# Weight halves read in place from an eight-slot ring, with the first expert layer's chunks gathered by GpSimd

**Profile.** The page is one execution under the profiler, slowest core; times in us unless marked ns, Lnnn a source line. Parts: engine busy times, 40 slices in busy tenths (PEclk is TensorE's granted clock), DMA queues, the critical chain, the costliest instruction groups (busy, mean ns, idle before and its releaser), DMA issues. The chain is left out here.

```text
span 327.6 us, 6424 instructions; the slowest of 8 cores (316.8 to 327.6 us)
## 1 busy us (share of the span) xinstructions
PE 284.0 (87%) x2646; PEld 229.1 (70%) x2654; DVE 199.3 (61%) x360; ACT 186.7 (57%) x317; POOL 143.9 (44%) x90
## 2 busy tenths in 40 slices
PE   1548939999999979999999869899577789999994
PEld 0437614888888868888888648777355568887883
DVE  2499591774775976473765646867846845733332
ACT  1565791689885748686758615666032738533440
POOL 3055554177999795959535720427900000400000
PEclk9999987999999999999999959888658557888887
DMA  3999992569987365848485640000000000000000
GB/s 79 305 288 273 254 299 79 207 193 261 265 252 248 123 247 145 265 154 256 163 246 198 221 166 2 3 4 0 0 2 0 2 2 1 2 0 3 0 2 32
DMA packets 25878, 42.92 MB, mean 131 GB/s; under 512 B 3012, under 2 KB 18680, under 8 KB 25336
## 3 DMA queue, kind: packets, MB, share of 16 engines
q1 hardware_dynamic: 24840, 42.11, 41.0%
q10 hardware_dynamic: 1008, 0.40, 0.4%
HBM read 42.24 MB, written 0.26 MB: 130 GB/s over the span
## 5 line engine op out<-in xcount | busy, mean ns | idle before, releaser
L184 POOL TENSOR_TENSOR g_ws_split<-g_ws_raw,g_ws_split 128x2048 bf16<-128x2048 f32 x26 | 115.9, 4466 | 110.9 <-ACT g_ws_split L180 110.9
L773 PE MATMUL banks<-g_sh_zt,g_ws_split 128*128 128x256 bf16 x960 | 117.1, 280 | 1.9 <-DVE g_e_hg L831 1.9
L773 PEld LDWEIGHTS banks<-g_sh_zt,g_ws_split 128*128 128x128 bf16 x960 | 95.9, 100 | 16.0 <-DVE g_e_hg L831 2.1
L180 ACT ACTIVATE g_ws_split<-g_ws_raw 128x1024 bf16<-128x1024 f32 x76 | 76.0, 1054 | 5.8 <-DMA g_ws_raw<-in_L_xattn_Wkv 3.4
L790 PE MATMUL banks<-g_ws_split,g_e_hg 128*128 128x256 bf16 x576 | 74.6, 284 | 0.1
L790 PEld LDWEIGHTS banks<-g_ws_split,g_e_hg 128*128 128x128 bf16 x576 | 58.4, 101 | 9.1 <-DVE g_e_hg L831 0.4
L831 DVE TENSOR_TENSOR g_e_hg<-banks,g_e_hg 128x512 bf16<-128x512 f32 x48 | 33.1, 689 | 43.1 <-ACT g_e_hg L815 43.1
L825 DVE SCALAR_TENSOR_TENSOR banks<-banks,g_eb_col,g_e_acted 128x256 f32<-128x256 f32 x64 | 28.2, 486 | 24.5 <-PE banks L773 24.5
L809 ACT ACTIVATE g_e_acted<-banks,g_eb_col 128x256 f32<-128x256 f32 x64 | 26.8, 471 | 20.6 <-PE banks L773 20.4
L815 ACT ACTIVATE g_e_hg<-banks 128x512 bf16<-128x512 f32 x48 | 28.6, 597 | 16.0 <-DVE banks L825 15.5
L184 DVE TENSOR_TENSOR g_ws_split<-g_ws_raw,g_ws_split 128x2048 bf16<-128x2048 f32 x12 | 31.2, 2598 | 1.1 <-ACT g_ws_split L180 1.1
(11 more groups left out here) (241 smaller groups left out, 310.7 us busy)
## 6 DMA issues: line engine op xcount, KB each, us to landing
g_ws_raw<-in_L_ffn_W SPq DMA_DIRECT2D x24, 1024.0 KB, 6.4
g_ws_raw<-in_L_ffn_w SPq DMA_DIRECT2D x16, 512.0 KB, 4.3
g_ws_raw<-in_L_xattn_Wkv SPq DMA_DIRECT2D x4, 1024.0 KB, 15.3
g_ws_raw<-in_L_xattn_Wq SPq DMA_DIRECT2D x1, 1024.0 KB, 4.8
g_ws_raw<-in_L_xattn_Wout SPq DMA_DIRECT2D x1, 1024.0 KB, 6.2
dp_ctx<-in_ctx SPq DMA_DIRECT2D x1, 512.0 KB, 9.6
g_sh_x<-in_x SPq DMA_DIRECT2D x1, 256.0 KB, 8.2
dp_win<-in_L_xattn_W_in SPq DMA_DIRECT2D x1, 256.0 KB, 10.0
```

Of the source, the lines that this page charges most:

```text
L180: act.activation(self.split[:, i % self.SPLIT, 0, cols], self.raw[:, i % self.RAW, cols], ACT.Copy).then_inc(self.s_high, 1)
L184: eng.tensor_tensor(self.split[:, i % self.SPLIT, 1, :], self.raw[:, i % self.RAW, :], self.split[:, i % self.SPLIT, 0, :], ALU.subtract). ...
L773: mm = pe.matmul(self.S.ps[:, bank, i * T:(i + 1) * T], self.in_weights(which, wp)[:, k, m * P:m * P + P], self.S.zt[:, ap, k, :], start=( ...
```

**Starting point.**

| what | value |
|---|---|
| time, median of 3 runs | 324.49 us (323.13 to 326.05) |
| the profiled execution, slowest core's span | 327.6 us (cores 316.8 to 327.6) |
| busy: PE, PEld | 284.0 (87%), 229.1 (70%) |
| busy: DVE, ACT, POOL | 199.3 (61%), 186.7 (57%), 143.9 (44%) |
| ACT copies to bf16, L180 x76 | 76.0 us |
| GpSimd subtractions, L184 x26 | 115.9 us, 4466 ns each |
| DVE subtractions, L184 x12 | 31.2 us, 2598 ns each |
| DMA queue q1 | 24840 packets, 42.11 MB |

**Task.**

```python
x = x + tanh(g_xattn[0]) * depool(layernorm(x), ctx, lens)      # small
x = x + tanh(g_ffn[0])   * experts0(layernorm(x))
x = x + tanh(g_xattn[1]) * cross_attention(layernorm(x), ctx)   # Wkv 512 x 2048, Wq, Wout
x = x + tanh(g_ffn[1])   * latent_attention_and_experts1(layernorm(x))

# experts0: 8 experts, all computed for all tokens, combined by a top-2 gate
h = einsum('td,edh->eth', xf, W0) + b0      # W0, W1: 8 x 256 x 1024
g = silu(einsum('td,edh->eth', xf, W1) + b1)
y = einsum('eth,ehd->etd', h * g, W2) + b2  # W2: 8 x 1024 x 256
out = einsum('te,etd->td', combine, y)
```

**Patch.** The float32 chunk stays in SBUF until it is used. Its high half is no longer a rounded copy but the upper 16 bits of each float32, read in place as a bf16 view with every second element; the low half is the rest, still computed by GpSimd or VectorE, in a ring of eight (so is the raw ring). The first expert layer's 24 chunks are laid out with 8 KB from consecutive rows in each partition, and the hidden index is interleaved, so a weight load takes every eighth element. GpSimd fetches these chunks with indirect DMAs, by a table of row numbers, and issues them in its own order between its subtractions. Norm, gate weights and biases are permuted to match. The rest of the diff bundles semaphores of the first block (`Steps`), without another order of work.

```diff
-    RAW, SPLIT = 4, 8
+    SLOTS = 8
-            self.sources += [[rows(A[n][e])] for n in ("L0_ffn_W1", "L0_ffn_W0", "L0_ffn_W2")]
+            self.sources += [[whole_rows(A[n][e])] for n in ("L0_ffn_W1", "L0_ffn_W0", "L0_ffn_W2")]   # "(p k) c -> p k c"
-        self.raw = c.sb("raw", [P, self.RAW, self.WIDTH])
-        self.split = c.sb("split", [P, self.SPLIT, 2, self.WIDTH], BF16)
+        self.raw = c.sb("raw", [P, self.SLOTS, self.WIDTH])
+        self.idx = c.sb("idx", [P, E], U32)
+        self.tables = [A[n].rearrange("e (p k) c -> (e p) (k c)", p=P) for n in ("L0_ffn_W1", "L0_ffn_W0", "L0_ffn_W2")]
+        self.lows = c.sb("lows", [P, self.SLOTS, self.WIDTH], BF16)
     def load(self, sp, i):
-        if i >= self.RAW:
-            sp.wait_ge(self.s_high, 2 * (i - self.RAW + 1))
-            self.ready(sp, i - self.RAW)
+        if i >= self.SLOTS:
+            sp.wait_ge(self.s_used, i - self.SLOTS + 1)
-    def high(self, act, i, half):
...
-        act.activation(self.split[:, i % self.SPLIT, 0, cols], self.raw[:, i % self.RAW, cols], ACT.Copy).then_inc(self.s_high, 1)
+    def gather(self, pool, i):
+        e, which = divmod(i - self.FFN0, 3)
+        if i >= self.SLOTS:
+            pool.wait_ge(self.s_used, i - self.SLOTS + 1)
+        pool.indirect_dma_start(out=self.raw[:, i % self.SLOTS, :], out_offset=None, in_=self.tables[which],
+                                in_offset=bass.IndirectOffsetOnAxis(ap=self.idx[:, e:e + 1], axis=0)).then_inc(self.s_gathered[i % self.SLOTS], 16)
+    def tops(self, i):
+        return self.raw[:, i % self.SLOTS, :].bitcast(BF16)[:, 1::2]
     def low(self, eng, i):
-        eng.wait_ge(self.s_high, 2 * (i + 1))
-        eng.tensor_tensor(self.split[:, i % self.SPLIT, 1, :], self.raw[:, i % self.RAW, :],
-                          self.split[:, i % self.SPLIT, 0, :], ALU.subtract
+        self.landed(eng, i)
+        eng.tensor_tensor(self.lows[:, i % self.SLOTS, :], self.raw[:, i % self.SLOTS, :], self.tops(i), ALU.subtract
...
-                        mm = pe.matmul(self.S.ps[:, bank, i * T:(i + 1) * T], self.in_weights(which, wp)[:, k, m * P:m * P + P],
+                        cols = slice(m, self.hid_rows * P, self.hid_rows) if self.gated else slice(m * P, m * P + P)
+                        mm = pe.matmul(self.S.ps[:, bank, i * T:(i + 1) * T], self.in_weights(which, wp)[:, k, cols],
...
         def _(sp):
-            for i in range(Stream.RAW):
+            for i in range(KC):
                 W.load(sp, i)
...
-            for i in range(Stream.RAW, Stream.FFN0 + 2):
-                W.load(sp, i)
             la.load(sp)
             gate1.load(sp)
-            for i in range(Stream.FFN0 + 2, Stream.N):
+            for i in range(Stream.Q, Stream.N):
                 W.load(sp, i)
...
         def _(pool):
+            for i in range(Stream.FFN0, Stream.FFN0 + 4):
+                W.gather(pool, i)
+            ahead = iter(range(Stream.FFN0 + 4, Stream.Q))
             for i in range(AHEAD):
                 if not W.on_vector(i):
                     W.low(pool, i)
+                if i >= Stream.FFN0:
+                    W.gather(pool, next(ahead))
             for e in range(E):
                 for i in batch(e):
                     if not W.on_vector(i):
                         W.low(pool, i)
+                    for j in itertools.islice(ahead, 1):
+                        W.gather(pool, j)
...
         def _(act):
-            split(0)
...
-            split(REST + 4)
```

More of the change, by code:

```diff
@@ L8 @@
+import itertools
 import math
@@ L16 @@
 I32 = mybir.dt.int32
+U32 = mybir.dt.uint32
 ACT = mybir.ActivationFunctionType
@@ L92, in sem, with __init__, wait @@
         return self.scope.sem(f"{self.stage}_{name}")
+class Steps:
+    def __init__(self, c, name, events):
+        self.sem = c.sem(name)
+        self.at = {event: i + 1 for i, event in enumerate(events.split())}
+    def wait(self, eng, event):
+        eng.wait_ge(self.sem, self.at[event])
 class Shared:
@@ L146, in __init__ @@
         assert len(self.sources) == self.N
-        self.raw = c.sb("raw", [P, self.RAW, self.WIDTH])
-        self.split = c.sb("split", [P, self.SPLIT, 2, self.WIDTH], BF16)
-        self.s_raw = [c.sem(f"raw{i}") for i in range(self.RAW)]
-        self.s_high, self.s_lowp, self.s_lowv, self.s_used = (c.sem(n) for n in ("high", "lowp", "lowv", "used"))
+        self.raw = c.sb("raw", [P, self.SLOTS, self.WIDTH])
+        self.idx = c.sb("idx", [P, E], U32)
+        self.tables = [A[n].rearrange("e (p k) c -> (e p) (k c)", p=P) for n in ("L0_ffn_W1", "L0_ffn_W0", "L0_ffn_W2")]
+        self.lows = c.sb("lows", [P, self.SLOTS, self.WIDTH], BF16)
+        self.s_raw = [c.sem(f"raw{i}") for i in range(self.SLOTS)]
+        self.s_gathered = [c.sem(f"gathered{i}") for i in range(self.SLOTS)]
+        self.s_lowp, self.s_lowv, self.s_used = (c.sem(n) for n in ("lowp", "lowv", "used"))
     def on_vector(self, i):
@@ L167, in load, with landed, gathers @@
             k, cols = src.shape[1], src.shape[2]
-            dst = self.raw[:, i % self.RAW, at:at + k * cols].rearrange("p (k c) -> p k c", k=k)
-            sp.dma_start(dst, src).then_inc(self.s_raw[i % self.RAW], 16)
+            dst = self.raw[:, i % self.SLOTS, at:at + k * cols].rearrange("p (k c) -> p k c", k=k)
+            sp.dma_start(dst, src).then_inc(self.s_raw[i % self.SLOTS], 16)
             at += k * cols
         assert at == self.WIDTH
-    def high(self, act, i, half):
[L174 to L179, removed]
-        act.activation(self.split[:, i % self.SPLIT, 0, cols], self.raw[:, i % self.RAW, cols], ACT.Copy).then_inc(self.s_high, 1)
+    def gather(self, pool, i):
[4 more added lines that the diff above has]
+                                in_offset=bass.IndirectOffsetOnAxis(ap=self.idx[:, e:e + 1], axis=0)).then_inc(self.s_gathered[i % self.SLOTS], 16)
+    def landed(self, eng, i):
+        same = [j for j in range(i % self.SLOTS, i + 1, self.SLOTS) if self.gathers(j) == self.gathers(i)]
+        sems = self.s_gathered if self.gathers(i) else self.s_raw
+        eng.wait_ge(sems[i % self.SLOTS], 16 * sum(len(self.sources[j]) for j in same))
+    def gathers(self, i):
+        return self.FFN0 <= i < self.Q
+    def tops(self, i):
+        return self.raw[:, i % self.SLOTS, :].bitcast(BF16)[:, 1::2]
     def low(self, eng, i):
-        eng.wait_ge(self.s_high, 2 * (i + 1))
-        eng.tensor_tensor(self.split[:, i % self.SPLIT, 1, :], self.raw[:, i % self.RAW, :],
-                          self.split[:, i % self.SPLIT, 0, :], ALU.subtract
+        self.landed(eng, i)
+        eng.tensor_tensor(self.lows[:, i % self.SLOTS, :], self.raw[:, i % self.SLOTS, :], self.tops(i), ALU.subtract
                           ).then_inc(self.s_lowv if self.on_vector(i) else self.s_lowp, 1)
@@ L191, in ready, with part @@
         eng.wait_ge(self.s_lowv if mine else self.s_lowp, sum(self.on_vector(j) == mine for j in range(i + 1)))
-    def part(self, i, a, k, at=0):
-        return self.split[:, i % self.SPLIT, a, at:self.WIDTH].rearrange("p (k c) -> p k c", k=k)
+    def part(self, i, a, k, at=0, size=WIDTH):
+        whole = self.tops(i) if a == 0 else self.lows[:, i % self.SLOTS, :]
+        return whole[:, at:at + size].rearrange("p (k c) -> p k c", k=k)
 class Depool:
     WINB, IDXB, ZB, OUTB = 4, 5, 6, 7
-    CONSTS = 10
+    CONSTS = 11
     def __init__(self, S, c, A):
@@ L234, in __init__ @@
         self.cg = c.sb("cg", [P, NT, D])
[L235 to L239, removed]
+        self.s_len, self.s_win, self.s_ctx, self.s_rows = (c.sem(n) for n in ("len", "win", "ctx", "rows"))
+        self.by_dve = Steps(c, "by_dve", "lensf hot step var diff meansq z0 z1 wTs pick")
+        self.by_act = Steps(c, "by_act", "ssq0 ssq1 decay root0 root1 ztc")
+        self.by_pe = Steps(c, "by_pe", "lengths hits steps wT zt out")
     def load(self, sp):
@@ L286, in squares @@
         for b in range(NT):
-            act.activation(self.sq[:, b, :], self.ctx[:, b, :], ACT.Square, accum_out=self.ssq[:, b:b + 1]).then_inc(self.s_ssq, 1)
+            act.activation(self.sq[:, b, :], self.ctx[:, b, :], ACT.Square, accum_out=self.ssq[:, b:b + 1]).then_inc(self.by_act.sem, 1)
     def copy_turned(self, act):
-        act.wait_ge(self.s_zt, 1)
-        act.activation(self.zT[:, :, :], self.S.ps[:, self.ZB, :].rearrange("p (t d) -> p t d", t=NT), ACT.Copy).then_inc(self.s_ztc, 1)
+        self.by_pe.wait(act, "zt")
+        act.activation(self.zT[:, :, :], self.S.ps[:, self.ZB, :].rearrange("p (t d) -> p t d", t=NT), ACT.Copy).then_inc(self.by_act.sem, 1)
     def decays(self, act):
-        act.wait_ge(self.s_diff, 1)
-        act.activation(self.decay[:, :, :], self.decay[:, :, :], ACT.Exp, scale=-DECAY_DT).then_inc(self.s_decay, 1)
+        self.by_dve.wait(act, "diff")
+        act.activation(self.decay[:, :, :], self.decay[:, :, :], ACT.Exp, scale=-DECAY_DT).then_inc(self.by_act.sem, 1)
     def mean_squares(self, dve):
```

(77 more changed lines are left out.)

48 lines of the change are left out of this document (19 added, 29 removed).

**Effect.** The kernel now needs 4.1% more time.

The changed kernel takes 338.29 us (median of 5 runs, 336.89 to 340.38) against 324.49 before (also 5 runs): a ratio of 1.041, 95% interval 1.037 to 1.045. It is slower by 13.8 us. The profiled execution has a span of 335.2 us on its slowest core, core 5.

A forecast was written before the change was run, and what follows sets the result against it. TensorE was taken to set the pace through the first expert layer. From 324.5 us, minus 6.5 (gate), plus 4 (chunk 5), plus 2 (Wkv), plus 1 (gathers), minus 1 (ScalarE) gave 324 us, range 313 to 347.

The forecast's parts named there:

- the 40% for slower: Whole kernel: the chance of 0.40 given to a time slower by over 1%, beside 0.32 faster and 0.28 within 1%.
- TensorE bounds the expert layer, and ScalarE's 76 us of copies lie beside it: First expert layer: TensorE, 30.00 of 30 us busy, sets the pace; removing most of ScalarE's 76.0 us of copies buys nothing.
- The gate's chain gives back 6.5 us: Ahead of the experts: 3.8 us of TensorE's wait and 2.7 us of slow clock come back, 6.5 us gained.
- Wkv lands later, 2 us: Before the experts: four gathers share the DMA with Wkv, which may land later, costing 2 us.
- Chunk 5's subtraction waits behind a gather, a 4 us stall: Start of the experts: chunk 5's subtraction waits behind the gather of chunk 8; TensorE stalls about 4 us.
- GpSimd's 24 gathers cost 1 us of stalls: GpSimd's queue: already 26.20 of 30 us busy, it gets 24 gathers on top, costing 1 us of stalls.
- ScalarE freed later gives 1 us: Later attention stages: ScalarE, freed there, gives 1 us back.
- The rival: weight loads of every eighth element slow the cadence, 347 us: Expert weight loads: 768 at 30 ns more than packed ones' 98 ns give 347 us; slower by over 1% had 0.40.

**Why the prediction missed.**

The prediction was 324 us, no change, and the kernel took 338.3 us. The main cause is where GpSimd's gathers stand in its in-order queue: the first expert layer took 142.6 us instead of 128.0. With the same chunks loaded by SyncE instead, so that GpSimd issued no gather, the layer took 128.6 us and the kernel 326.1 us, like the kernel before beside it (326.1). The range of 313 to 347 us held the measured time by luck: its upper end came from longer weight loads, which cost nothing, and the 40% for slower were placed mostly on them. Step by step:

- **TensorE bounds the expert layer, and ScalarE's 76 us of copies lie beside it.** Right. With the halves read in place and the chunks loaded by SyncE, the layer took 128.6 us, against 128.0 with the copies.
- **The gate's chain gives back 6.5 us, as no subtraction of GpSimd stands in it.** Right: from the last key matmul to the last gate bias matmul it took 13.1 us instead of 19.1. When four gathers were moved behind two subtractions, which put these back into that stretch, it took 18.5, and with the chunks loaded by SyncE, which puts them back too, 21.7. The gain comes from the same wait as the stall of 3 us below: GpSimd stands at a gather until the gate is done.
- **Wkv lands later, 2 us.** The right mechanism, mis-sized. On the slowest core Wkv landed 27.9 us after issue instead of 15.3, and the last key matmul started 7.0 us later. With the first four gathers issued only behind GpSimd's subtraction of the third Wkv chunk, the experts started 7.8 us earlier and the kernel took 329.8 us. Four chunks of 1 MB beside four others nearly doubled the landing time; that there was no room could be read from a DMA share of 0.97 between 10 and 30 us in the windows view of the kernel before (core 6).
- **Chunk 5's subtraction waits behind a gather, a 4 us stall.** Right in kind, and 3.03 us on every core.
- **GpSimd's 24 gathers cost 1 us of stalls.** This is the step that failed, and the main cause of the slowdown: the layer grew by 14.6 us, of which the stall behind chunk 5 is 3.03. I asked only whether GpSimd would keep up, and mostly it did. What the gathers changed is *when* it subtracts: often right behind a gather, in pairs of some 4.7 us. Two small VectorE operations took 4.42 and 4.01 us beside such pairs, where they took 1.34 and 0.17 us in the kernel before, with GpSimd at a short operation or idle. In the changed kernel GpSimd came to the same point of its program 51.0 us after the first expert's start instead of 34.8, so these two met its long subtractions. TensorE stood for 5.45 us and went on at a granted clock of 0.50, the 1.2 GHz level (on core 0, 19 matmuls in 4 us, where it does 38 at full clock). Moving these small operations to three pairs of hidden rows later took 8.2 us off the layer. Moving four gathers behind two subtractions took off 5.7 us: the 3.03 us stall and the one some 18 us into the layer, of 0.4 to 2.1 us by core. With both moved, the layer took 128.9 us instead of 142.6, though all 24 gathers remained.
- **ScalarE freed later gives 1 us.** Too small: the attention stages took 78.5 us instead of 82.4, and in all six kernels without the copies between 77.7 and 78.6. Which of the removed copies did it was not tried.
- **The rival: weight loads of every eighth element slow the cadence, 347 us.** Wrong, though the outcome lay on its side. The loads did get longer (a median of 143 ns, 98 before), but TensorE did 94 matmuls in 10 us, the pace of before (278 in 30 us), and with SyncE's loads the layer was back at 128.6 us with the same weight loads. I took 98 ns in a cadence of 108 ns for a limit with 10 ns of room; loads of 143 ns at one per 106 ns must overlap each other.

The Trainium skill, SBUF — State Buffer, section "Door 1: The DMA port swizzle", says that reads which go to a new 16-byte line each time pay a penalty. The longer loads agree with that: 143 ns with steps of 16 and 32 bytes, 98 ns with a step of 4 bytes. No cost to the matmuls was seen here.

The sum by what was measured: +7.0 for Wkv, -6.0 for the gate's chain, +14.6 for the layer, -3.9 for the attention stages and +0.5 at the end make +12.2 us, against 11.0 us in the median core's span (319.95 to 330.95) and 13.8 us in time. Medians of parts don't add up exactly, and the time is that of the slowest core.

**What to carry to other kernels.**

When DMAs are moved to an engine that also computes, its load is the lesser question. Write down its new order, and ask of each wait in it which computation now stands behind that wait, and what its next long operations will collide with; with GpSimd, look at VectorE's small operations first. A DMA stream that starts earlier takes its time from the stream that is needed first: hold the prefetch back until the urgent loads have landed.

**What the runs showed of the hardware.**

- A gather of 128 rows of 8 KB keeps GpSimd for 0.95 us. Issued while VectorE ran a subtraction with two operands in SBUF, it took 2.83 us (core 5 of the changed kernel, from 71.68 us; VectorE's subtraction ran until 73.68).
- A VectorE operation that started during a gather did not get its turn between the gather and the subtraction of 3.6 us issued right behind it: 4.42 us for a tensor-scalar operation whose twin took 0.40, 4.01 us for a cast that takes 0.17 to 0.22, and 6.37 us for a subtraction that takes 2.3 us alone.
- Where no such subtraction followed, the same tensor-scalar operation took 0.36 us when it started 0.13 us into a gather, and its twin 0.70 us when it started 0.39 us into it. And four GpSimd subtractions in a row without a gather were enough to stretch two VectorE operations on 16 numbers per partition to 2.96 and 3.52 us.
- A weight load of 128x128 bf16 took 98 ns from packed elements, 98 ns from every second element (the queries' weights after), and 143 ns where the step was eight elements in the packed low half or eight float32 in the raw chunk (both 143), with no change in the cadence of 256-column matmuls.
- GpSimd's subtraction of a 128x2048 tile took 3.61 us with the high half read as a view of the float32 chunk, 4.08 us with it in a tile of its own in the kernel before.
